# A hybrid block on one core: residual sum, router norm and logits of the mixer moved into the mixer loop

## The chip, the cores and the metric

One core of a Trainium2 chip runs the whole program. The metric is the device time of one execution in microseconds. The kernel before took 1963.41 us, the median of three runs (1954.38 to 1964.32).

## The reference

The block takes `x` of 2 x 2048 tokens with 256 features, in float32, and computes

```python
x = x + mamba2_mixer(layernorm(x))      # W_in, conv of 4 taps, SSD scan of 8 heads x 64, gate, RMS norm, W_out
x = moe(layernorm(x)) + x               # router: 8 experts, best 2; each 256 -> 2 x 512 -> 256
x = x + attention(...)                  # LayerNorm, qkv, softmax, w_out
x = moe(layernorm(x)) + x
```

The attention couples only the two batch rows at one position, so that it runs over tokens in chunks. What matters here lies between the mixer and the first experts: `x + mixer`, the layer norm of that sum (mean and 1/sqrt of the variance over 256 features), the router's logits (norm times an 8 x 256 matrix), the best two of 8 experts with their softmax weights, and the lists of tokens by expert.

## The kernel before

Tokens are cut into 16 chunks (`NC`) of 128 positions, and a chunk holds both batch rows, `q = 2c + b` with `b` 0 or 1. `X` holds the whole input in the on-chip memory, `KEEP` takes the mixer's outputs, `W1` the first weights of the eight experts; while the mixer runs, `W1` also holds the mixer's own operands (the low parts of its inputs lie where experts 0 to 3 will). Products are split in a high and a low part, three matmuls for one (L227 to L229).

The program is written out by engine, each with its own stream, and order between them is kept by semaphores. The streams meet at `barrier`. They are: load and first norm; `mixer` (L1038 for VectorE, L1352 for ScalarE, L1756 for TensorE), an iteration of which handles chunk `c` and prepares chunk `n = c + 1`; the router; the experts (71 tiles of 128 tokens); the attention; the router again; the experts again.

In the mixer's iteration TensorE makes the input products of the next chunk (`xbc`), ScalarE moves them out of their banks and signals `taken` (L1299), VectorE runs the convolution's taps on them (L973), masks the decays (L988), spreads `dt` (L1034), TensorE multiplies inside the chunk (`within`, L1732), transposes the output (`y_back`, L1744), makes the decay products of the next chunk (L1710) and multiplies with `W_out` (`mix_out`); ScalarE takes exponentials of the decays (L1310), rounds the transposed outputs (L1318), applies silu to the gate (L1336). VectorE's last operation of an iteration is `rest(c, 1)`, L1028. GpSimd scales states and prepares inputs.

After the loop come a barrier and the router's first part. VectorE turns the sums of squares into `RST2` with a square root on ScalarE (`root`), adds `KEEP * RST2` to `X` for all 32 pieces (`residual`, L1085, with statistics L1090), forms mean and 1/sqrt in two halves (`rstd_steps`), and writes normed rows (`norm_dve`, L319) into four buffers; SyncE stores each of them to the rows in DRAM (`norm_sp`, L370), TensorE transposes them (L342) and multiplies with the router's weights (L351) into bank 2, ScalarE copies between the two (L333). The sum itself is stored by two DMAs. ScalarE's queue issues the loads of W2, of the eight W1 and of the bias B2 after the barrier (L556 to L562), and rounds W2 (`round_w2`, L548) in the midst of the norm; VectorE subtracts the rounded part (`rest_w2`, L553). Then `route_dve` (L429 to L539) does all of the choice and the lists, with small matmuls (L586 to L594); SyncE loads B1 into `X` once that is stored, and stores the weights. A barrier, and the experts start with a gather by GpSimd (L623) and a transpose (L642).

The attention of this kernel has its router's norm in its loop: `spreads` and `scales` on VectorE (L1126 to L1158, 1/sqrt by an integer start and three Newton steps), `next_normed`, `next_transposed` and `logits` on ScalarE (L1427, L1434, L1438) and TensorE (L1871, L1878), `store_chunk` on SyncE. After it, `route_dve` comes first and `rest_w2` behind it.

Of the kernel before, what the change touches and what calls it, by code (L numbers as in the profile page):

```python
# [12 lines left out]
P = 128  # L13
# [34 lines left out]
def hybrid_block(nc: bass.Bass, u, w_in, conv_w, conv_b, dt_bias, a_log, d_skip, norm_w, w_mix_out,  # L48
# [8 lines left out]
    with ctx:  # L57
# [95 lines left out]
        stored_x, zeroed = [sem(f"stored_x{b}") for b in range(2)], sem("zeroed")  # L153
# [43 lines left out]

        SP_ = [ACC.rearrange("p m b t -> p (m b t)")[:, i * 256:(i + 1) * 256] for i in range(6)]
# [86 lines left out]
        class Norm:  # L285
# [3 lines left out]
            def __init__(self, tag, xnb, xt, w8, mean, rstd, keep, store):  # L289
                self.xn, self.tr, self.xt, self.pj = (  # L290
                    sem(f"{n}_{tag}") for n in ("normed", "transposed", "xt_ready", "projected"))
                if keep:
                    self.kept = sem(f"kept_{tag}")
                self.st = [sem(f"normed_stored{s}_{tag}") for s in range(4 if store else 0)]
                self.xnb, self.xT, self.w8, self.mean, self.rstd = xnb, xt, w8, mean, rstd
                self.keep, self.store = keep, store
# [14 lines left out]
        def norm_dve(dve, N, between=()):  # L311
            def body(i, s):
                c = 4 * i + s
                need(dve, N.tr, c - 3)
                if N.store:
                    need(dve, N.st[s], 16 * i)
# [7 lines left out]
        def norm_act(act, N, between=()):  # L324
            def body(i, s):
                c = 4 * i + s
                need(act, N.pj, c - 1)
                if N.keep:
                    need(act, N.kept, c - 1)
                act.wait_ge(N.tr, c + 1)  # L330
                if N.keep:
                    act.activation(XHI[:, ds(2 * c, 2), :], BK[s % 2][:, :].rearrange("p (b d) -> p b d", b=2), ACT.Copy)
                act.activation(N.xT[:, s % 2], BK[s % 2][:, :], ACT.Copy).then_inc(N.xt, 1)  # L333
            chunks(act, body, between)
# [29 lines left out]
        def norm_sp(sp, N, between=()):  # L364
            rows = xn_dram[0:NTOK].rearrange("(b l) d -> b l d", b=2)

            def body(i, s):
                c = 4 * i + s
                sp.wait_ge(N.xn, c + 1)
                sp.dma_start(rows[:, ds(c * P, P), 0:D].rearrange("b p d -> p b d"),  # L370
                             N.xnb[:, s].rearrange("p (b d) -> p b d", b=2)).then_inc(N.st[s], 16)
            chunks(sp, body, between)
            for s in range(4):
                sp.wait_ge(N.st[s], 16 * (NC // 4))

        wdt = WIN[:, :, DI + CONV:DI + CONV + H]
        norm_a = Norm("a", XNB0, XT0, wdt, MEAN, RSTD, True, False)
# [6 lines left out]
            "xtr", "xs", "xdt", "xdec", "dx", "square")}  # L384
# [36 lines left out]
        norm_f = Norm("f", G["XNB"], G["XT"], wr8, MEAN, RSTD, False, True)  # L421

        def route_dve(dve, st, f, logits, rows_stored):

# [4 lines left out]
            st(dve.tensor_tensor(v3(sc), v3(logits), repeat(ROUTE_B[:, 0:E], NQ), ALU.add))  # L429
# [129 lines left out]
        def load_w1(eng, first):  # L559
            for e in range(first, E):  # L560
                eng.dma_start(W1v[:, e], w1[e].rearrange("(k p) n -> p k n", p=P)).then_inc(loaded_w1, 16)
# [6 lines left out]
        def route_sp(sp, f):  # L568

            if f == 0:  # L570
                for b in range(2):
                    sp.wait_ge(stored_x[b], 16)
            else:
                sp.wait_ge(A["sum_stored"], 16 * NC)
# [257 lines left out]
        def _(sp):  # L832
# [12 lines left out]
            barrier(sp)  # L845
            barrier(sp)

            def store_x(dst, n):
                for b in range(2):
                    sp.dma_start(dst[b * L:(b + 1) * L, :].rearrange("(c p) d -> p c d", p=P),  # L850
                                 Xv.rearrange("p (c b) d -> p c b d", b=2)[:, :, b, :]).then_inc(stored_x[b], 16)
            def store_sum():
                sp.wait_ge(root_ready, 4)
                store_x(acc_dram, 0)
            norm_sp(sp, norm_f, [lambda: None, store_sum])
# [4 lines left out]
            sums, rows = (d[0:NTOK].rearrange("(b l) d -> b l d", b=2) for d in (acc_dram, xn_dram))  # L860
# [29 lines left out]
            load_w1(sp, E - 1)  # L890
            route_sp(sp, 1)
# [5 lines left out]
        def _(dve):  # L897
# [139 lines left out]

            def mixer(c, n):  # L1038
# [28 lines left out]
                if c is not None:  # L1067
                    rest(c, 1)
                st.clear()
            mixer(None, 0)  # L1070
            mixer(0, 1)
            with dve.Fori(1, NC - 1) as c:
                mixer(c, c + 1)
            mixer(NC - 1, None)
            barrier(dve)


            st(dve.tensor_scalar(VARE[:, :], SS, 1.0 / DI, EPS, ALU.mult, ALU.add))
            st.after()
            root(dve, st, 2, VARE, RST2)  # L1080
            st.clear()
            def residual(lo, hi):

                with dve.Fori(lo, hi) as i:
                    added = [st(dve.scalar_tensor_tensor(Xv[:, ds(4 * i + j, 1), :], KEEPv[:, ds(4 * i + j, 1), :],  # L1085
                                                         RST2[:, ds(4 * i + j, 1)], Xv[:, ds(4 * i + j, 1), :],
                                                         ALU.mult, ALU.add)) for j in range(4)]
                    for j in range(4):
                        st.after(added[j])
                        st(dve.bn_stats(STv[:, ds(4 * i + j, 1), :], Xv[:, ds(4 * i + j, 1), :]))  # L1090
                    st.clear()


            first, second = slice(0, NQ // 2), slice(NQ // 2, NQ)
            residual(0, 4)
            rstd_steps(dve, st, 3, first)
            st.clear()

            def second_half():
                residual(6, 8)  # L1100
                rstd_steps(dve, st, 4, second)
                st.clear()

            norm_dve(dve, norm_f, [lambda: residual(4, 6), second_half])
            rest_w2(dve, 0)
            dve.wait_ge(norm_f.pj, NC)

            def rows_stored():
                for stored in norm_f.st:
                    dve.wait_ge(stored, 16 * (NC // 4))  # L1110
            route_dve(dve, st, 0, BK[2][:, 0:NQ * E], rows_stored)
# [151 lines left out]
            route_dve(dve, st, 1, LOGITS, lambda: dve.wait_ge(A["rows_stored"], 16 * NC))  # L1263
# [7 lines left out]
        def _(act):  # L1271
# [79 lines left out]

            def mixer(c, n):  # L1352
                last_out = not (c is None or isinstance(c, int) and c == 0)
                if n is not None:
                    pre(n, (lambda: po_out(c - 1, 1)) if last_out else (lambda: None))
                if c is not None:
# [8 lines left out]
                    zs(c, 1)  # L1365
                    yt(c, 0)
# [3 lines left out]
                if c is not None:  # L1370
                    po_out(c, 0)
                    yt(c, 1)
# [5 lines left out]
            with act.Fori(1, NC - 1) as c:  # L1378
# [3 lines left out]
            po_out(NC - 1, 1)  # L1382
            barrier(act)
            load_w2(act, 0)
            act_root(act, 2)
            load_w1(act, 0)
            act_root(act, 3, slice(0, NQ // 2))
            norm_act(act, norm_f, [lambda: None, lambda: act_root(act, 4, slice(NQ // 2, NQ)),
# [587 lines left out]
```

## Time and profile before

| what | value |
|---|---|
| median of 3 runs | 1963.41 us (1954.38 to 1964.32) |
| profiled execution, its own time | 1965.26 us |
| span of that execution | 1963.5 us |
| TensorE busy | 1714.9 us, 87% |
| VectorE busy | 1275.2 us, 65% |
| ScalarE busy | 780.6 us, 40% |
| GpSimd busy | 675.1 us, 34% |
| mean granted clock of TensorE | 0.919 |
| DMA | 100.02 MB |

Times in the profile count from the span's start. The granted clock is a share of 2.4 GHz; 0.5 is the level of 1.2 GHz. "Idle before" in a row names what ended the idle time of that engine ahead of the group. DVE is VectorE, ACT ScalarE, PE TensorE, POOL GpSimd, SP SyncE; a q behind the name is the engine's instruction queue.

### The profile page before, as it was taken

Reading aid. Unit: us, or ns where it says so; the run is one execution under the profiler, and the core shown is the slowest. Engines: PE = TensorE matmul, PEld = TensorE weight load, DVE = VectorE, ACT = ScalarE, POOL = GpSimd, SP = SyncE. Lnnn points to the kernel's source line nnn. Section 1 sums busy time; section 2 is a strip of 40 time slices with the busy share of each in tenths; the row PEclk is TensorE's granted clock in tenths of the full one; section 3 lists DMA queues with packets and bytes.
Section 4 is the critical chain, followed back from the end, with each engine's and each line's share of the span. In section 5 each row is a group of like instructions: output and inputs, shape, how many; then the busy total and the mean of one; then the engine's idle time right before and its main releaser. Section 6 shows DMA issues by size and latency. Waiting matters only on the chain. (4 is left out here: it accounts for less than half of the span.)

```text
span 1963.5 us, 33484 instructions
## 1 busy us (share of the span) xinstructions
PE 1714.9 (87%) x9112; PEld 1295.0 (66%) x9113; DVE 1275.2 (65%) x2718; ACT 780.6 (40%) x1560; POOL 675.1 (34%) x788
## 2 busy tenths in 40 slices
PE   3789999999846499999999199999994699999997
PEld 3777877877736366666666188888884466666664
DVE  5377676676665756666666267777767666666664
ACT  2478667767623022222222244444533122222221
POOL 2232233233210045555554322221210255555553
PEclk9999889988865599999999699999996699999999
DMA  4000000000068023223322501100006133323322
GB/s 142 1 1 1 0 0 0 0 0 0 0 230 293 20 44 49 46 46 49 49 46 44 168 6 33 43 32 21 22 27 236 20 49 49 46 47 49 49 45 37
DMA packets 80085, 100.02 MB, mean 51 GB/s; under 512 B 17936, under 2 KB 71440, under 8 KB 79536
## 3 DMA queue, kind: packets, MB, share of 16 engines
q0 software_dynamic: 27408, 38.22, 12.2%
q1 hardware_dynamic: 43312, 42.47, 6.5%
q10 hardware_dynamic: 9328, 18.88, 2.6%
q8 instruction: 18, 0.29, 0.1%
q14 instruction: 19, 0.16, 0.0%
HBM read 63.50 MB, written 36.05 MB: 51 GB/s over the span
## 5 line engine op out<-in xcount | busy, mean ns | idle before, releaser
L654 PE MATMUL BK<-W,KEEP 128*128 x1136 | 546.0, 604 | 2.4 <-ACT KEEP L680 2.4
L654 PEld LDWEIGHTS BK<-W,KEEP 128*128 128x128 f32 x1136 | 195.7, 192 | 152.9 <-issue 146.7
L689 ACT ACTIVATE HIDDEN_HI<-BK 128x512 fp32r<-128x512 f32 x142 | 84.8, 597 | 468.3 <-PE BK L664 468.3
L973 DVE SCALAR_TENSOR_TENSOR PHASE<-PHASE 128x256 f32<-128x256 f32 x288 | 134.0, 532 | 103.2 <-ACT PHASE L1299 103.2
L621 POOL COPY IDC<-IDX 128x1 int32 (+1 forms) x142 | 103.7, 730 | 218.6 <-SPq L146 199.3
L227 PE MATMUL BK<-W_HI,HIDDEN_HI 128*128 x568 | 171.6, 302 | 3.4 <-DVE HIDDEN_LO L754 3.4
L229 PE MATMUL BK<-W_HI,HIDDEN_LO 128*128 x568 | 159.5, 281 | 0.0
L228 PE MATMUL BK<-W_LO,HIDDEN_HI 128*128 x568 | 159.3, 280 | 0.0
L623 POOL DMA_INDIRECT KEEP<-xn_dram,IDC x142 | 143.3, 1009 | 41.5 <-POOL IDC L621 41.5
L696 DVE COPY GATE<-KEEP 128x1 f32 x142 | 21.9, 154 | 192.3 <-PE BK L654 192.3
L705 DVE TENSOR_TENSOR KEEP<-BK,X 128x512 f32<-128x512 f32 x142 | 98.3, 692 | 70.2 <-PE BK L654 70.2
L1585 POOL TENSOR_TENSOR PHASE<-PHASE 128x512 f32<-128x512 f32 x32 | 41.5, 1295 | 255.7 <-ACT PHASE L1345 255.7
L680 ACT ACTIVATE KEEP<-BK 128x256 f32<-128x256 f32 x142 | 54.8, 386 | 184.1 <-PE BK L642 184.1
L634 POOL DMA_INDIRECT out<-KEEP,IDC x71 | 114.0, 1606 | 37.2 <-POOL IDC L632 37.2
L634 POOL DMA_INDIRECT acc_dram<-KEEP,IDC x71 | 113.1, 1594 | 35.5 <-POOL IDC L632 35.5
L1624 POOL TENSOR_TENSOR KEEP<-KEEP,PHASE 128x512 f32<-128x512 f32 x32 | 40.0, 1250 | 246.5 <-PE BK L1831 245.1
L664 PEld LDWEIGHTS BK<-CST,KEEP 128*128 128x128 f32 x568 | 70.9, 141 | 74.5 <-issue 74.5
L632 POOL COPY IDC<-IDX 128x1 int32 (+1 forms) x142 | 25.8, 181 | 266.7 <-DVE KEEP L718 261.8
L710 DVE SCALAR_TENSOR_TENSOR KEEP<-KEEP,GATE 128x512 f32<-128x512 f32 x142 | 106.7, 751 | 12.8
L227 PE MATMUL BK<-ATT_W_HI,ATT_X_HI 128*128 128x512 f32 x256 | 104.9, 410 | 10.0 <-POOL ATT_X_LO L1617 10.0
L701 DVE TENSOR_TENSOR HIDDEN_LO<-BK,HIDDEN_HI 128x512 fp32r<-128x512 f32 x140 | 96.8, 692 | 21.5 <-ACT HIDDEN_HI L689 12.9
L227 PEld LDWEIGHTS BK<-W_HI,HIDDEN_HI 128*128 128x128 f32 x568 | 107.2, 189 | 5.4 <-issue 5.4
(283 smaller groups left out, 4410.5 us busy)
## 6 DMA issues: line engine op xcount, KB each, us to landing
W<-in_w ACTq DMA_DIRECT2D x8, 1024.0 KB, 16.7
xn_dram<-KEEP SPq DMA_DIRECT2D x32, 256.0 KB, 2.2
X<-in_b SPq DMA_DIRECT2D x2, 4096.0 KB, 16.0
X<-in_u SPq DMA_DIRECT2D x2, 2048.0 KB, 12.5
PHASE<-in_w ACTq DMA_DIRECT2D x1, 4096.0 KB, 14.3
acc_dram<-X SPq DMA_DIRECT2D x2, 2048.0 KB, 10.4
X<-acc_dram SPq DMA_DIRECT2D x16, 256.0 KB, 5.3
out<-X SPq DMA_DIRECT2D x16, 256.0 KB, 2.1
```

What stands on the lines that cost most here:

```text
L227: pe.matmul(out, hi, w_hi, start=start, stop=False)
L228: pe.matmul(out, hi, w_lo, start=False, stop=False)
L229: return pe.matmul(out, lo, w_hi, start=False, stop=stop)
L621: st(eng.tensor_copy(IDC[:, p:p + 1], IDX[:, ds(t, 1)]))
L623: eng.indirect_dma_start(out=XG[:, p, :], out_offset=None, in_=xn_dram, in_offset=bass.IndirectOffsetOnAxis(ap=IDC[:, p:p + 1], axis=0)).t ...
L634: eng.indirect_dma_start(out=acc, out_offset=bass.IndirectOffsetOnAxis(ap=IDC[:, 2 + p:3 + p], axis=0), in_=YO[:, p, :], in_offset=None, c ...
L654: i = eng.matmul(BK[2 * p + n][:, :], XTF[:, p, k, :], W1v[:, ds(e, 1), k, n * HF:(n + 1) * HF], start=k == 0, stop=k == KD - 1)
L689: eng.activation(HTH[:, p], BK[5][:, :], ACT.Copy).then_inc(r["hth"], 1)
L701: eng.tensor_tensor(HTL[:, 1 - p], BK[5][:, :], HTH[:, 1 - p].bitcast(f32), ALU.subtract).then_inc(r["ht"], 1)
L705: eng.tensor_tensor(HB[:, p], BK[2 * p + 1][:, :], B1[:, ds(e, 1), HF:2 * HF], ALU.add).then_inc(r["hb"], 1)
L710: eng.scalar_tensor_tensor(HB[:, p], HB[:, p], GATE[:, p:p + 1], HA[:, p], ALU.mult, ALU.mult).then_inc(r["gated"], 1)
L973: ins = dve.scalar_tensor_tensor(ACC[:, m], XB[:, m, :, s:s + P], CW[:, m, s:s + 1], ACC[:, m], ALU.mult, ALU.add)
```

## The change

The mixer's iteration `c` gets a last step on VectorE (`sums`), which adds the mixer's output of chunk `c - 1` to `X`, takes its statistics, and forms mean and 1/sqrt of chunk `c - 2`, with the attention's steps in place of ScalarE's square root. From iteration 3 on, ScalarE norms the rows of chunk `c - 3` into one buffer, TensorE transposes them into the gate's bank, ScalarE copies them, TensorE makes the logits, and ScalarE copies these into a spare end of `KEEP`. SyncE stores sum and rows of each chunk, and loads W1 of experts 0 to 3 where the mixer's inputs have been used up. Iterations 1 and 2 are written out, as 0 was; the loop proper runs from 3 to 14. Behind it the last three chunks are done one by one. `residual`, `rstd_steps` for the second norm, `norm_f` and `norm_sp` are gone. After the barrier SyncE issues W2, W1 of experts 4 to 7 and B2, `route_dve` starts at once, its first addition in two parts, and `rest_w2` follows it. `load_w1` now loads one expert. The second router changes only in the shape of its logits.

```diff
@@ SyncE, after the first barrier
+            for c in range(NC):
+                store_sum(c)
+                store_rows(c)
+                if c % 4 == 0:
+                    sp.wait_ge(M["xbc"], 3 * (c + 4))
+                    sp.wait_ge(M["xts"], c + 4)
+                    load_w1(sp, c // 4)
             barrier(sp)
-            norm_sp(sp, norm_f, [lambda: None, store_sum])
+            load_w2(sp, 0)
+            sp.wait_ge(M["rows_stored"], 16 * NC)
+            for e in range(4, E):
+                load_w1(sp, e)
+            load_b2(sp)
             route_sp(sp, 0)
@@ VectorE
+            def rsqrt4():
+                bits = LNP4.bitcast(i32)
+                st(dve.tensor_single_scalar(bits, LN4.bitcast(i32), 1, ALU.arith_shift_right))
+                st.after()
+                st(dve.tensor_scalar(bits, bits, -1.0, RSQRT_BITS, ALU.mult, ALU.add))
+                for n in range(3):
+                    st.after()
+                    st(dve.tensor_tensor(LNT4, LNP4, LNP4, ALU.mult))
+                    st.after()
+                    st(dve.scalar_tensor_tensor(LNT4, LNT4, -0.5, LN4, ALU.mult, ALU.mult))
+                    st.after()
+                    if n < 2:
+                        st(dve.scalar_tensor_tensor(LNP4, LNT4, 1.5, LNP4, ALU.add, ALU.mult))
+
+            def sums(c):
+                summed, normed = not isinstance(c, int) or c <= NC, not isinstance(c, int) or c >= 2
+                if summed:
+                    dve.wait_ge(M["square"], 2 * c)
+                    st(dve.tensor_scalar(LN4[:, 0:2], SS[:, ds(2 * c - 2, 2)], 1.0 / DI, EPS, ALU.mult, ALU.add))
+                if normed:
+                    dve.wait_ge(M["sum"], c - 1)
+                    st(dve.tensor_scalar(LN4[:, 2:4], LNV2[:, :, 1], EPS, None, ALU.add))
+                st.after()
+                rsqrt4()
...
+                if summed:
+                    st.after()
+                    dve.wait_ge(M["po_out"], 2 * c)
+                    for b in range(2):
+                        q = 2 * c - 2 + b
+                        st(dve.scalar_tensor_tensor(Xv[:, ds(q, 1), :], KEEPv[:, ds(q, 1), :], RST2[:, ds(q, 1)],
+                                                    Xv[:, ds(q, 1), :], ALU.mult, ALU.add))
+                    st.after()
+                    for b in range(2):
+                        st(dve.bn_stats(LNS2[:, b], Xv[:, ds(2 * c - 2 + b, 1), :]))
+                    st.after()
+                    st(dve.bn_aggr(LNV2[:, 0], LNS2[:, 0]))
+                    dve.bn_aggr(LNV2[:, 1], LNS2[:, 1]).then_inc(M["sum"], 1)
@@ VectorE, end of an iteration, and after the loop
                     rest(c, 1)
+                    if not (isinstance(c, int) and c == 0):
+                        sums(c)
...
+            sums(NC)
+            sums(NC + 1)
             barrier(dve)
...
-            norm_dve(dve, norm_f, [lambda: residual(4, 6), second_half])
+            dve.wait_ge(M["logits_out"], NC)
+            route_dve(dve, st, 0, [lv[:, :, 2 * D - (2 - b) * E:2 * D - (1 - b) * E] for b in range(2)], lambda: None)
             rest_w2(dve, 0)
@@ ScalarE, in an iteration and after the loop
                     zs(c, 1)
+                    if third:
+                        next_normed(c - 3)
+                        next_transposed(c - 3, 7)
                     yt(c, 0)
...
                     po_out(c, 0)
+                    if third:
+                        logits(c - 3, 7)
                     yt(c, 1)
...
+            for k in range(NC - 3, NC):
+                next_normed(k)
+                next_transposed(k, 5 + k % 2 * 2)
+                logits(k, 5 + k % 2 * 2)
             barrier(act)
@@ TensorE, in an iteration
                     within(c, 1)
+                    if third:
+                        next_transposed(c - 3, 7, 2 * c + 2)
                     y_back(c, 0)
                 if n is not None:
                     decay(n, 0)
                 if c is not None:
                     mix_out(c, 0)
+                    if third:
+                        logits(c - 3, 7)
                     y_back(c, 1)
```

## Rows read from the trace of the kernel before

**Rows 1.** Windows: us, busy (count) of PE, PEld, DVE, ACT, POOL; clock, DMA share, GB/s.

```profile
300.00:350.00 50.00, 45.87 (x276) 37.85 (x275) 33.85 (x54) 35.05 (x77) 17.38 (x18) 0.90 0.00 0
550.00:600.00 50.00, 21.55 (x101) 20.46 (x102) 29.44 (x90) 7.85 (x15) 0.00 (x0) 0.54 0.83 309
```

**Rows 2.** Timeline, mixer's end to first expert, TensorE, then VectorE: start, us, idle before.

```profile
557.33 0.41 PE L229 MATMUL BK<-MIX_OUT_HI,MIX_YT_LO 128*128 128x256 f32 x1
...
680.77 0.69 PE L642 MATMUL BK<-CST,KEEP 128*128 128x128 f32 x2 [5.31 <-DMA KEEP<-xn_dram,IDC]
...
554.07 0.69 DVE L1028 TENSOR_TENSOR MIX_YT_LO<-BK,MIX_YT_HI 128x512 fp32r<-128x512 f32 x1 [2.53 <-ACT MIX_YT_HI L1318]
...
562.05 1.67 DVE L1085 SCALAR_TENSOR_TENSOR X<-KEEP,RST,X  x4 [0.51 <-DVE RST L261]
...
625.65 8.90 DVE L553 TENSOR_TENSOR W_LO<-PHASE,W_HI 128x2048 fp32r<-128x2048 f32 x4
636.03 0.42 DVE L429 TENSOR_TENSOR KEEP<-BK,ROUTE_B 128x256 f32<-128x256 f32 x1 [1.48 <-PE BK L351]
```

**Rows 3.** Timeline of VectorE in the mixer loop: the last L1028 and the taps behind it.

```profile
326.56 0.68 DVE L1028 TENSOR_TENSOR MIX_YT_LO<-BK,MIX_YT_HI 128x512 fp32r<-128x512 f32 x1
333.72 2.46 DVE L973 SCALAR_TENSOR_TENSOR PHASE<-PHASE 128x256 f32<-128x256 f32 x4 [6.47 <-ACT PHASE L1299]
...
507.48 2.46 DVE L973 SCALAR_TENSOR_TENSOR PHASE<-PHASE 128x256 f32<-128x256 f32 x4 [6.47 <-ACT PHASE L1299]
```

**Rows 4.** Waits from 220 to 500 us: us in total, times, longest.

```profile
DVE PHASE L973 <- ACT PHASE L1299: 58.3, 9, 6.5
...
ACT MIX_YT_HI L1318 <- PE BK L1744: 37.5, 10, 4.3
...
PE BK L1732 <- DVE PHASE L1034: 16.3, 10, 1.6
```

**Rows 5.** Timeline of ScalarE in the loop: the load before the decays.

```profile
321.95 1.28 ACT L1310 ACT_TABLE_LOAD   x1 [1.17 <-PE BK L1710]
```

**Rows 6.** Timeline of VectorE and ScalarE at the end of the attention.

```profile
1485.31 0.75 DVE L1126 BATCH_NORM_STATS2 PHASE<-X 128x6 f32<-128x256 f32 x2
...
1488.87 0.16 DVE L1158 SCALAR_TENSOR_TENSOR KEEP<-PHASE,KEEP 128x4 f32<-128x4 f32 x1
...
1489.07 1.09 ACT L1427 ACTIVATE KEEP<-X,KEEP 128x256 f32<-128x256 f32 x2 [2.18 <-DVE KEEP L1158]
...
1493.92 0.18 ACT L1438 ACTIVATE PHASE<-BK 128x16 f32<-128x16 f32 x1 [1.96 <-PE BK L1878]
```

**Rows 7.** Timeline of TensorE in the attention: transposes and logits, each with its successor.

```profile
1467.66 0.60 PE L1871 MATMUL BK<-CST,KEEP 128*128 128x128 f32 x4
1468.02 0.36 PE L227 MATMUL BK<-ATT_W_HI,ATT_O_HI 128*128 128x256 f32 x1
...
1472.34 0.95 PE L1878 MATMUL BK<-WR,KEEP 128*128 128x8 f32 x8
1473.15 1.07 PE L1831 MATMUL BK<-CST,KEEP 128*128 128x128 f32 x8
```

**Rows 8.** Timeline of the second routing: its start, and the first transpose of the experts.

```profile
1494.21 0.42 DVE L429 TENSOR_TENSOR KEEP<-PHASE,ROUTE_B 128x256 f32<-128x256 f32 x1 [5.18 <-POOLq L146]
...
1547.43 0.69 PE L642 MATMUL BK<-CST,KEEP 128*128 128x128 f32 x2 [13.72 <-DMA KEEP<-xn_dram,IDC]
```

**Rows 9.** The queue of SyncE in that stage, its last issues.

```profile
1503.52 19.38 SPq L578 DMA_DIRECT2D xn_dram<-KEEP  x2
```

**Rows 10.** Windows of three iterations, and the first one's L1732.

```profile
135.10:161.60 26.50, 25.20 (x174) 21.04 (x171) 20.07 (x34) 20.92 (x46) 9.33 (x9) 1.00 0.00 1
305.59:333.72 28.13, 26.06 (x170) 22.33 (x170) 20.32 (x34) 20.88 (x46) 8.82 (x9) 0.94 0.00 0
333.72:363.51 29.79, 27.72 (x170) 23.40 (x170) 20.46 (x35) 20.88 (x46) 8.56 (x9) 0.89 0.00 0
...
139.42 1.97 PE L1732 MATMUL BK<-PHASE,W 128*128 128x64 f32 x16 [0.45 <-DVE PHASE L1034]
```

More of the change, by code:

```diff
@@ L362, in norm_pe @@
             project(NC // 4 - 1, 3)
[L364 to L374, printed above, removed]
         wdt = WIN[:, :, DI + CONV:DI + CONV + H]
-        norm_a = Norm("a", XNB0, XT0, wdt, MEAN, RSTD, True, False)
+        norm_a = Norm("a", XNB0, XT0, wdt, MEAN, RSTD)
         wr8 = WR[:, :].rearrange("p (k n) -> p k n", k=KD)
@@ L383, in hybrid_block @@
             "decay", "masked", "y2", "st", "y1", "y2_read", "y1_read", "st_read", "y", "scaled", "ytr", "yth", "yt", "po", "po_out",
[L384 removed]
+            "xtr", "xs", "xdt", "xdec", "dx", "square", "ln", "sum", "xn", "xn_tr", "xn_t", "logits", "logits_out",
+            "sum_stored", "rows_stored")}
         ROUTE = {n: sem(f"route_{n}") for n in (
@@ L1377, in _ @@
             mixer(0, 1)
-            with act.Fori(1, NC - 1) as c:
+            mixer(1, 2)
+            mixer(2, 3)
+            with act.Fori(3, NC - 1) as c:
                 mixer(c, c + 1)
@@ L1755, in mix_out, with next_transposed, logits @@
                 i.then_inc(M["po"], 1)
+            def next_transposed(k, bank, zs=None):
+                if zs is not None:
+                    pe.wait_ge(M["zs"], zs)
+                pe.wait_ge(M["xn"], k + 1)
+                for j in range(2 * KD):
+                    i = pe.transpose(BK[bank][:, j * P:(j + 1) * P], XN0[:, j // KD, (j % KD) * P:(j % KD + 1) * P], ident)
+                i.then_inc(M["xn_tr"], 1)
+            def logits(k, bank):
+                pe.wait_ge(M["xn_t"], k + 1)
+                for b in range(2):
+                    for j in range(KD):
+                        n = b * KD + j
+                        i = pe.matmul(BK[bank][:, b * E:(b + 1) * E], XNT0[:, n * P:(n + 1) * P] if n < 3 else XNT1, wr8[:, j, :], start=j == 0, stop=j == KD - 1)
+                i.then_inc(M["logits"], 1)
             def mixer(c, n):
+                third = c is not None and (not isinstance(c, int) or c >= 3)
                 if n is not None:
@@ L1784, in _ @@
             mixer(0, 1)
-            with pe.Fori(1, NC - 1) as c:
+            mixer(1, 2)
+            mixer(2, 3)
+            with pe.Fori(3, NC - 1) as c:
                 mixer(c, c + 1)
```

147 lines of the change are left out of this document (82 added, 65 removed).

## The prediction, as written before the changed kernel was run

> **What bounds the kernel now.** I read the busy time by stage first, then the timelines of TensorE and VectorE around the step that moves, then the waits of the mixer loop, and last the end of the attention, where this kernel already does in its loop what the change brings to the mixer.
>
> In the mixer loop TensorE is busy 45.9 of 50 us at a mean clock of 0.90, with no DMA. From 550 to 600 it is busy 21.6 us at about the half clock, while the DMA engines move 309 GB/s [rows 1]. So there is a stage between loop and experts that no compute engine fills: from the last matmul of the mixer (557.33) to the first transpose of the experts (680.77), 123.4 us. VectorE's routing starts at 636.03; what stands before it is the residual sum, the norm, its rows and logits, and the rounding of W2 (625.65 to 634.55) [rows 2].
>
> In the loop an iteration is a ring. VectorE starts its taps when ScalarE has emptied the input banks (333.72, after an idle time of 6.47 us) [rows 3]; from 220 to 500 us that wait is 58.3 us in nine iterations. TensorE waits 1.6 us in each for VectorE's L1034 before it starts `within` (L1732), and ScalarE 3.75 us (37.5 in ten) for TensorE's L1744 [rows 4]. The ring is taps, mask and L1034 on VectorE, then TensorE from L1732 to the end of the decay products, then ScalarE, whose table load at 321.95 starts as those end [rows 5] and which works on till 333.7, when the taps start. What is put on TensorE between L1732 and L1710, or on ScalarE between 321.95 and 333.7, lengthens the iteration. VectorE has its hole before the taps, TensorE 1.6 us before L1732, ScalarE over 3 us before L1318.
>
> **The change, part by part.** *VectorE in the loop (`sums`).* The attention's twin is two bn_stats, two bn_aggr and fourteen operations on 2 to 6 columns; from the start of L1126 (1485.31) to the end of L1158 (1489.03) it takes 3.7 us [rows 6]. `sums` has one small operation more (0.1) and two residual sums (half of 1.67 for four, 0.85 [rows 2]): 4.7 us. It stands after the last L1028, which ends at 327.24, in the hole before 333.72 [rows 3], so it costs nothing, with 1.8 us to spare. What it waits for (`square` and `po_out` of the chunk before) is half an iteration old. With the cover gone it would cost up to 4.7 us in each of 14 iterations, 66 us.
>
> *TensorE.* Four transposes before `y_back(c, 0)`: in the attention 0.36 us from their start to that of the next instruction [rows 7], here about 0.4; they stand on the ring. The normed rows that they wait for are ready, since ScalarE makes them in its hole after `zs(c, 1)`. Eight instructions of logits take 0.81 us from start to start [rows 7]. They stand behind the decay products, off the ring, but ahead of `y_back(c, 1)`, the next input products and `x_back`: all of these come 1.2 us later. ScalarE's `xs` waits some 0.5 us for that, and the wait of 1.6 us before L1732 takes up what is left [rows 4].
>
> *ScalarE.* Norming two rows (1.09 us [rows 6]) and two copies lie in the hole before L1318; `yt` behind them comes 0.5 us later, of which 0.4 is TensorE's own delay. The copy of the logits, 0.18 us [rows 6], lies on the ring. So an iteration grows by 0.4 + 0.2 = 0.6 us, and the twelve iterations of the loop proper (3 to 14) by 7.2. Bounds: 0.2 an iteration (the copy alone, if the transposes fall where another engine is late) and 1.5 (both TensorE steps and copies in full).
>
> *SyncE.* 32 stores of 256 KB and four loads of 1 MB go into a loop whose DMA engines are idle [rows 1]. Behind a load in the queue stands only the next store, due an iteration later; rows wait only for the store of an iteration ago. Nothing.
>
> *The end of the loop.* Chunks 13 to 15 are still to do. The last L1028 (554.07) [rows 2] comes 1.9 us later: 0.7 for transposes and copies ahead of `yt(15, 0)`, 1.2 for logits at a clock between the levels; it ends at 556.6. `sums(15)` takes 4.7, to 561.3. Then three chunks follow one after another, since ScalarE copies the logits of one before it norms the next. The twin takes 5.03 us at the half clock, from L1427 (1489.07) to the end of L1438 (1494.10) [rows 6]; 5.3 with the copy in two parts. VectorE is ahead: `sums(16)` ends at 566.0, `sums(17)` at 568.6. 561.3 + 15.9 = 577.2: there routing starts, not at 636.03: 58.8 us won. Bounds: 3.3 us earlier if VectorE alone set it, 4 later if a chunk also waited for the store of the one before.
>
> *Routing.* The rounding of W2 moves behind the routing, as in the second router. There it is 53.2 us from L429 (1494.21) to the first transpose (1547.43) [rows 8], here 44.7 (636.03 to 680.77 [rows 2]): 8.5 us given back, close to the 8.9 of L553.
>
> *Transfers.* After the loop 13 MB are left (W2, four experts, B2, B1). The second router moves 10 MB, and SyncE's last issues, held up behind them, end at 1522.9, 28.7 us after its start [rows 8, 9]. By that pace 13 MB need 37 us, at the 309 GB/s of [rows 1] 42; both end before the rounding does (about 50). Nothing.
>
> **The sum.** 7.2 - 58.8 + 8.5 = -43.1 us. The profiled execution took 1965.26 us (its span 1963.5): 1922.2. The median of the runs shown, 1963.41, lies 1.85 lower: 1920.
>
> **Rivals.**
> *The clock stays up.* Iterations differ by their stretch at 1.2 GHz: 28.13 us at a mean of 0.94, 29.79 at 0.89, and the loop's first 26.50 at 1.00, whose wait before L1732 was only 0.45 us [rows 10]. If the added TensorE work shortened that wait so far that the clock no more fell, an iteration would be 27.1 us in place of 28.8 (from 161.60 to 507.48 by twelve [rows 3, 10]): 12 x -1.7 = -20.6 instead of +7.2, and the time 1892. For it: 0.2 to 0.5 us of the wait go. Against: by my reckoning 1.1 us and more stay, and at 1.6 it fell each time. The Trainium skill's page "TensorE: Matmul & The Clock Gate" (section "What's actually happening") has a gate that passes half the pulses after idleness and all of them once the array is busy; by that rule added matmuls help, and the iteration at 1.00 agrees.
>
> *The clock stays down longer.* Short and long iterations alternate now; with another length they need not. If all were long: 29.79 + 0.6 = 30.4, 12 x 1.6 = 18.7 in place of 7.2, 1932. If all were short, 1912.
>
> *Slower than before: `sums` on the ring.* If its chain of dependent small operations took more than the hole of 6.5 us, the taps would start late, and all behind them. Each us over the hole then costs 14; it takes over 3 us, that is a `sums` of over 9.5, to lose all that is won. With 4 us over, 56 us: 1976. Against it: that is twice the twin's pace. For it: 1.8 us to spare is not much.
>
> *The step does not win what it says.* If the transfers left after the loop set the start of the experts, say at two thirds of the second router's pace, 55 us against 50: 5 us lost, 1925.
>
> **How the numbers follow.** Forecast (ring as reckoned, clock as now) 0.62; clock up 0.16; clock down longer 0.14; transfers 0.04; `sums` on the ring 0.04. The predicted time is the first, 1920. The range goes from near the clock-up case to past the all-long one: 1896 to 1935. Faster by over 0.5% (10 us, about what this kernel's measurement can tell): 0.93; within that 0.03; slower 0.04.
>
> **What would show it.** Right: iterations of 28.7 and 30.4 us, `sums` ending over 1 us before the taps; routing at about 584 us (577 + 7); the first expert 53 us after it; no wait for DMA between. Wrong: iterations of 27 us at clock 1.00, or all over 30; taps that follow bn_aggr without a gap; three chunks at the end that take more than 16 us; a barrier before the experts that waits for SyncE.

## The result, and the profile after

The changed kernel takes 1887.67 us (median of 4 runs, 1887.28 to 1891.96), the kernel before 1961.29 in the same session (4 runs, 1954.38 to 1964.32): a ratio of 0.963, 95% interval 0.960 to 0.966. The profiled execution is the longest of the four, 1891.96 us with a span of 1890.2; the one of before had 1963.5. The forecast was 1920, range 1896 to 1935: the sign is right, the time is 32 us off and outside the range.

Windows of the changed kernel (columns as in [rows 1]):

```profile
300.00:350.00 50.00, 47.86 (x347) 42.23 (x347) 43.24 (x104) 42.46 (x95) 16.33 (x17) 1.00 0.13 42
550.00:600.00 50.00, 18.89 (x75) 16.80 (x75) 45.56 (x87) 9.20 (x7) 0.00 (x0) 0.50 0.77 276
```

The first row answers to the first of [rows 1]: VectorE has gone from 33.9 to 43.2 busy us and ScalarE from 35.1 to 42.5, and still the loop is faster. The granted clock, 0.90 before, is 1.00.

From the last L1030 of the mixer to the first transpose of the experts, timeline of the changed kernel (start, us, what it waited for), VectorE, ScalarE, TensorE:

```profile
531.07 0.69 DVE L1030 TENSOR_TENSOR MIX_YT_LO<-BK,MIX_YT_HI 128x512 fp32r<-128x512 f32 x1 [4.32 <-ACT MIX_YT_HI L1350]
...
551.79 0.50 DVE L419 TENSOR_TENSOR KEEP<-KEEP,ROUTE_B 128x128 f32<-128x128 f32 x2 [8.13 <-POOLq L146]
...
592.75 8.90 DVE L544 TENSOR_TENSOR W_LO<-PHASE,W_HI 128x2048 fp32r<-128x2048 f32 x4
...
536.38 1.09 ACT L1393 ACTIVATE W<-X,MEAN,RSTD 128x256 f32<-128x256 f32 x2 [1.21 <-DVE STATS L1089]
...
541.35 0.18 ACT L1406 ACTIVATE KEEP<-BK 128x16 f32<-128x16 f32 x1 [1.96 <-PE BK L1837]
...
551.50 0.18 ACT L1406 ACTIVATE KEEP<-BK 128x16 f32<-128x16 f32 x1 [1.97 <-PE BK L1837]
...
605.00 0.69 PE L630 MATMUL BK<-CST,KEEP 128*128 128x128 f32 x2 [13.63 <-DMA KEEP<-xn_dram,IDC]
```

These answer to [rows 2]. The three chunks at the end take 15.30 us from 536.38 to 551.68; routing starts at 551.79 (636.03 before), the experts at 605.00 (680.77 before), 53.21 us behind the routing, with the rounding of W2 now between.

Where the 75.8 us between the two first transposes are, by the start of each chunk's first mask instruction on VectorE (L988, now L990): the loop, from chunk 0 to chunk 15, takes 427.43 us before (110.97 to 538.40) and 401.37 after (111.86 to 513.23), 26.1 less; the loop starts 0.9 later. From chunk 15's mask to the routing it is 97.63 us before and 38.56 after, 59.1 less; from there to the experts 44.74 and 53.21, 8.5 more. -26.1 + 0.9 - 59.1 + 8.5 = -75.8. Of these 2.5 us are missing in the span (-73.3). They come between the first transpose of the experts and the second routing, in code that wasn't changed: 813.44 us before and 816.21 after. It looks like more than one execution's accident: the three runs below that are built on the kernel before have 812.9 to 814.5 us there, and the four built on the changed kernel that leave this stretch and the routing ahead of it as they are have 814.6 to 815.5. In the attention the step from one chunk's statistics on VectorE to the next is some 21.85 us in the first group and 21.94 in the second. What makes it so stays open.

So the end of the loop came out as reckoned, and the loop itself didn't. Its turn in the changed kernel, `sums` and the taps of the next chunk on VectorE:

```profile
289.24 0.69 DVE L1030 TENSOR_TENSOR MIX_YT_LO<-BK,MIX_YT_HI 128x512 fp32r<-128x512 f32 x1
289.84 0.17 DVE L1060 TENSOR_SCALAR STATS<-PHASE 128x2 f32 x1
...
294.77 0.15 DVE L1089 BATCH_NORM_AGGREGATE STATS<-STATS 128x2 f32<-128x6 f32 x1
296.35 1.68 DVE L975 SCALAR_TENSOR_TENSOR PHASE<-PHASE 128x256 f32<-128x256 f32 x4 [1.43 <-ACT PHASE L1331]
```

`sums` runs from 289.84 to 294.92, 5.1 us, and 1.43 us of VectorE's idle time of 6.47 [rows 3] are left. But the taps take 1.68 us where they took 2.46. The waits of the changed kernel from 220 to 500 us (us in total, times, longest) against [rows 4]:

```profile
DVE PHASE L975 <- ACT PHASE L1331: 14.4, 10, 1.4
...
PE BK L1798 <- issue: 9.8, 11, 0.9
ACT PHASE L1376 <- PE BK L1758: 7.8, 10, 0.8
```

TensorE's wait for VectorE's product with dt (1.6 us in each iteration before, ahead of `within` of the first sequence) is gone. The 0.9 us that stand ahead of L1798 (`within`, L1732 before) belong to the second sequence and have no releaser. ScalarE now waits 0.8 us for `x_back` (L1758), where it waited for nothing. One turn of each kernel shows what that does. Before, timeline:

```profile
333.68 0.28 ACT L1344 ACTIVATE PHASE<-BK 128x128 f32<-128x128 f32 x1
...
334.71 1.19 POOL L1585 TENSOR_TENSOR PHASE<-PHASE 128x512 f32<-128x512 f32 x1 [15.46 <-ACT PHASE L1345]
...
337.24 1.39 DVE L1034 TENSOR_TENSOR PHASE<-PHASE 128x512 f32<-128x512 f32 x1
...
338.77 3.15 PE L1732 MATMUL BK<-PHASE,W 128*128 128x64 f32 x16 [1.63 <-DVE PHASE L1034]
```

and windows of the same iteration, cut just behind TensorE's wait:

```profile
336.00:339.00 3.00, 1.32 (x4) 0.55 (x5) 3.00 (x4) 2.97 (x8) 3.00 (x3) 1.00 0.00 0
339.00:342.00 3.00, 3.00 (x17) 3.00 (x17) 2.30 (x5) 2.90 (x8) 1.98 (x2) 0.55 0.00 0
342.00:345.50 3.50, 3.50 (x8) 2.40 (x8) 3.40 (x6) 0.74 (x2) 0.00 (x0) 0.50 0.00 0
345.50:363.51 18.01, 17.78 (x134) 16.04 (x133) 9.49 (x20) 12.95 (x28) 2.29 (x4) 0.98 0.00 0
```

TensorE is busy 1.32 of 3 us at the full clock, and then works without a gap at the half clock, from 339.4 to 346.1. In the short iteration before it the half clock lasts from 312.0 to 315.4.

The changed kernel, the same places:

```profile
323.30 1.67 DVE L975 SCALAR_TENSOR_TENSOR PHASE<-PHASE 128x256 f32<-128x256 f32 x4 [1.43 <-ACT PHASE L1331]
...
324.06 0.28 ACT L1376 ACTIVATE PHASE<-BK 128x128 f32<-128x128 f32 x1 [0.79 <-PE BK L1758]
...
324.89 1.21 DVE L990 TENSOR_TENSOR W<-W,BK 128x1024 f32<-128x1024 f32 x1
...
325.08 1.04 POOL L1649 TENSOR_TENSOR PHASE<-PHASE 128x512 f32<-128x512 f32 x1 [17.50 <-ACT PHASE L1377]
...
326.02 0.68 DVE L1036 TENSOR_TENSOR PHASE<-PHASE 128x512 f32<-128x512 f32 x1
...
327.21 1.89 PE L1798 MATMUL BK<-PHASE,W 128*128 128x64 f32 x16
```

Count from the first tap. Before, ScalarE copies `xs` as the taps start (333.72), GpSimd's product starts 1.0 us behind the first tap and lies beside the taps: 2.46 us. In the changed kernel the copy comes 0.8 us behind the first tap, GpSimd starts 1.8 us behind it, when the taps are over: 1.67 us. The product with dt has 0.68 in place of 1.39. `within` starts 3.9 us behind the first tap in place of 5.05, and takes 1.9 us at the full clock in place of 3.15 (2.1 to 3.4 in the other iterations of the kernel before from 190 us on, by how much of it falls into the slow stretch). Two successive iterations of the changed kernel, windows; the last two of [rows 10] had 28.13 and 29.79 us, while here all ten between 217.07 and 486.62 are alike:

```profile
297.95:324.89 26.94, 25.68 (x183) 22.21 (x182) 23.44 (x56) 22.43 (x51) 9.12 (x9) 1.00 0.19 58
324.89:351.85 26.96, 25.72 (x183) 22.22 (x182) 23.45 (x57) 22.47 (x51) 9.09 (x9) 1.00 0.06 19
```

Two things are thus mixed, the clock and the meeting of GpSimd with VectorE, and three parts of the change could be what does it: `sums`, TensorE's added work, or ScalarE's. The runs take them apart.

### The profile page after: what moved, and what is told of

It reads as the page before. It is cut to its first block and busy times, and to the rows that moved or that the text cites. A ratio compares the mean times of both kernels' runs of the same rounds, so it can differ in the third digit from the quotient of the medians.

```text
span 1890.2 us, 33640 instructions
## 1 busy us (share of the span) xinstructions
PE 1673.1 (89%) x9112; PEld 1259.1 (67%) x9113; DVE 1289.4 (68%) x2938; ACT 795.8 (42%) x1620; POOL 679.8 (36%) x788
## 5 line engine op out<-in xcount | busy, mean ns | idle before, releaser
L975 DVE SCALAR_TENSOR_TENSOR PHASE<-PHASE 128x256 f32<-128x256 f32 x288 | 124.9, 500 | 38.0 <-ACT PHASE L1331 38.0
L1649 POOL TENSOR_TENSOR PHASE<-PHASE 128x512 f32<-128x512 f32 x32 | 34.3, 1072 | 277.5 <-ACT PHASE L1377 277.4
## 6 DMA issues: line engine op xcount, KB each, us to landing
PHASE<-in_w SPq DMA_DIRECT2D x2, 4096.0 KB, 14.7
```

The costliest lines, as they stand in the source:

```text
L975: ins = dve.scalar_tensor_tensor(ACC[:, m], XB[:, m, :, s:s + P], CW[:, m, s:s + 1], ACC[:, m], ALU.mult, ALU.add)
```

## The experiments

Iterations are given as the distance between the first mask instructions of successive chunks. The kernel before alternates between 28.13 and 29.79, a mean of 28.96. In the session of the first four runs the kernel before had a median of 1964.42 us.

**`sums` alone (x1_sums_only).** The changed kernel, the third step only for the last three chunks; the rows of the others are stored without the norm, their logits are left out, and the counts that the waits ask for are changed to fit:

```diff
-                third = c is not None and (not isinstance(c, int) or c >= 3)
+                third = False
```

> The changed kernel with the third steps of chunks 0 to 12 (norm on ScalarE, transposes, logits and their copies) left out of the loop; their rows in memory get the residual sum instead, and the logits of these chunks aren't computed. VectorE's `sums`, the stores and the half of W1 stay in the loop, chunks 13 to 15 are done behind it. Theory A (TensorE's work and ScalarE's copies at the turn of the iteration keep the two engines that share a path apart): without the third steps ScalarE's copies of xs are again ready before the taps end, the taps go back from 1.67 to 2.46 us and the copy with dt from 0.68 to 1.39, TensorE waits again some 1.6 us ahead of `within`, the clock falls in some iterations, and an iteration takes 28 to 29 us: about 1887.7 + 13 x 1.5 = 1907, from 1900 to 1915. Theory B (VectorE's longer way through `sums` alone moves the loop into the better order; iterations 1 and 2 of the changed kernel, with `sums` and without the third steps, took 26.08 and 25.88 us): iterations of 25.9 us, some 1 us below the changed kernel's 26.96, in all about 1887.7 - 13 = 1875.

Measured: 1915.12 us. Windows of two iterations:

```profile
302.20:330.33 28.13, 26.08 (x173) 22.42 (x172) 24.48 (x56) 20.86 (x45) 9.07 (x10) 0.94 0.05 19
331.27:361.02 29.75, 27.72 (x171) 23.68 (x171) 24.59 (x56) 20.85 (x47) 8.50 (x10) 0.89 0.05 18
```

To 0.05 us these are the two iterations of the kernel before, and TensorE's wait for the product with dt is back (14.7 us in 9). So `sums`, 5 us of VectorE in each iteration, costs nothing, as forecast, and gains nothing inside the loop: theory B is false there. Its grounds, the iterations 1 and 2 that are written out, are a case of their own. Here too they take 25.79 and 25.88 us, GpSimd starts 1.5 us behind the first tap and the taps take 1.67; the first pass in the loop has 1.04 and 2.46. Writing the code out thus moves GpSimd against the taps as well. Whether the kernel before, written out, would gain in this way no run tests. The loss against the changed kernel is 27.5 us where theory A had 19, since I took 1.5 us an iteration for 2.0.

**TensorE's added work alone (x4_te_work).** The kernel before, with

```diff
                     within(c, 1)
+                    pe.wait_ge(M["zs"], 2 * c + 2)
+                    for j in range(4):
+                        pe.transpose(BK[7][:, j * P:(j + 1) * P], CST[:, C_ONE:C_ONE + P], ident)
                     y_back(c, 0)
...
                     mix_out(c, 0)
+                    for j in range(4):
+                        pe.matmul(BK[7][:, (j // 2) * E:(j // 2 + 1) * E], CST[:, C_ONE:C_ONE + P], wr8[:, j % 2, :],
+                                  start=j % 2 == 0, stop=j % 2 == 1)
                     y_back(c, 1)
```

> The kernel before with the TensorE instructions of the third step alone in the loop: four 128x128 transposes ahead of the product with the old state of the first sequence and four matmuls of 8 columns ahead of that of the second, on constants, their results used by nothing; no `sums`, no normed rows, no stores. Theory A and theory C both have the loop gain here if TensorE's work is what does it (1.1 us of TensorE's work at a place where ScalarE then waits for it, so GpSimd starts later; and less idle time of TensorE): iterations near 27 us, 1961 - 14 x 1.8 = 1936. Theory B (VectorE's `sums` is what does it): iterations of 28.8 us or up to 0.6 more, 1961 to 1970.

Measured: 1940.41 us, ratio 0.990 (0.987 to 0.993). Timeline and, below it, a window:

```profile
323.51 1.67 DVE L973 SCALAR_TENSOR_TENSOR PHASE<-PHASE 128x256 f32<-128x256 f32 x4 [6.36 <-ACT PHASE L1299]
...
324.33 0.28 ACT L1344 ACTIVATE PHASE<-BK 128x128 f32<-128x128 f32 x1 [0.85 <-PE BK L1692]
...
325.35 1.04 POOL L1585 TENSOR_TENSOR PHASE<-PHASE 128x512 f32<-128x512 f32 x1 [17.50 <-ACT PHASE L1345]
```

```profile
325.10:352.00 26.90, 25.69 (x183) 22.20 (x182) 19.33 (x35) 20.86 (x46) 9.02 (x9) 1.00 0.00 0
```

Useless instructions, and the kernel before gets 24 us faster, iteration for iteration what the changed one has (26.90 against 26.96). TensorE's added work is enough for the loop's gain. Which of its two parts does it, the transposes or the logits ahead of `x_back`, the runs don't separate. This run also splits the total: against this kernel the change is worth 1940.41 - 1887.67 = 52.7 us, and that is the end of the loop and the routing, which the forecast had at 58.8 - 8.5 = 50.3.

**The clock alone (x5_filler).** The added work does two things: it fills idle time of TensorE, and it makes ScalarE's copies late. Here the idle time alone is filled; GpSimd keeps its place:

```diff
                     increment(c, 0)
+                    pe.wait_ge(M["zs"], 2 * c + 1)
+                    for j in range(6):
+                        pe.matmul(BK[7][:, :].rearrange("p (h i) -> p h i", h=4), identb,
+                                  maskb.unsqueeze(1).broadcast_to([P, 4, P]), start=True, stop=True)
                     within(c, 0)
```

> The kernel before with six matmuls of 128x512 in bf16 (results used by nothing) just ahead of `within` of the first sequence, where TensorE waited 1.63 us for VectorE's product with dt; nothing else is changed, so GpSimd and VectorE stand to each other as before. Theory C (the clock alone): the idle time is filled, the granted clock stays 1.00 through the loop, and iterations take 28.1 us or less instead of 28.8 (every second one 29.8): 1961 - 7 x 1.65 = 1949 or below. Theory A: the clock is only part of it; taps and product with dt keep 2.46 and 1.39 us, an iteration stays at 28 us, and the total is near 1950, well above the 1887.7 + 59 + 6 of a full gain in the loop (1935). If the clock is not what costs the second kind of iteration, 1961 or, where the six matmuls outlast the wait, up to 1970.

Measured: 1945.08 us, ratio 0.992 (0.989 to 0.994). Timeline, then a window:

```profile
327.02 2.46 DVE L973 SCALAR_TENSOR_TENSOR PHASE<-PHASE 128x256 f32<-128x256 f32 x4 [6.19 <-ACT PHASE L1299]
...
328.04 1.15 POOL L1585 TENSOR_TENSOR PHASE<-PHASE 128x512 f32<-128x512 f32 x1 [15.49 <-ACT PHASE L1345]
...
330.28 1.46 PE L1774 MATMUL BK<-CST 128*128 128x512 bf16 x6
...
330.53 1.39 DVE L1034 TENSOR_TENSOR PHASE<-PHASE 128x512 f32<-128x512 f32 x1
...
332.07 1.97 PE L1732 MATMUL BK<-PHASE,W 128*128 128x64 f32 x16 [0.34 <-DVE PHASE L1034]
```

```profile
329.40:356.61 27.21, 26.18 (x177) 21.62 (x177) 20.80 (x36) 20.86 (x47) 9.46 (x10) 1.00 0.00 0
```

VectorE and GpSimd still meet (2.46 and 1.39), the clock is 1.00, and every iteration takes 27.21 us, 1.75 less than the mean of before: that is what the clock alone gives. `within` lasts 1.97 us in place of 3.15, though six matmuls of 1.46 us stand ahead of it. The total is the one of theory C (1949 or below); I had expected iterations of 28 us.

**GpSimd later, nothing else (x3_xs_later).** The kernel before, with

```diff
+                    act.activation(W1[:, at_w1 + 6 * D:at_w1 + 6 * D + 512], CST[:, 0:512], ACT.Copy)
                     xs(c, 0)
```

> The kernel before with one more ScalarE activation of 128x512 (about 0.6 us, its output is used by nothing) ahead of the copies of xs of the first sequence, so that GpSimd starts on them 0.6 us later. Theory A (VectorE's taps and copy with dt are lengthened by 1.5 us where GpSimd's two products run beside them): GpSimd starts at 1.6 instead of 1.0 us behind the first tap, the four taps take 1.7 to 1.9 us instead of 2.46, TensorE's wait ahead of `within` shrinks, and iterations go from a mean of 28.8 towards 27: a total of 1935 to 1950 against 1961. Theory C (only TensorE's own added work matters, by keeping the clock up): no gain, 0.6 us a iteration more on ScalarE is hidden or costs up to 0.6 x 14 = 8 us: 1961 to 1970.

Measured: 1931.58 us, ratio 0.985 (0.981 to 0.989). Timeline, then a window:

```profile
319.78 0.69 ACT L1359 ACTIVATE W<-CST 128x512 f32<-128x512 f32 x1
319.99 1.67 DVE L973 SCALAR_TENSOR_TENSOR PHASE<-PHASE 128x256 f32<-128x256 f32 x4 [6.19 <-ACT PHASE L1299]
...
321.39 1.18 POOL L1586 TENSOR_TENSOR PHASE<-PHASE 128x512 f32<-128x512 f32 x1 [15.87 <-ACT PHASE L1345]
...
322.71 1.40 DVE L1034 TENSOR_TENSOR PHASE<-PHASE 128x512 f32<-128x512 f32 x1
...
324.26 1.97 PE L1733 MATMUL BK<-PHASE,W 128*128 128x64 f32 x16 [0.45 <-DVE PHASE L1034]
```

```profile
321.58:348.00 26.42, 25.04 (x172) 20.96 (x171) 20.00 (x35) 21.26 (x47) 9.46 (x10) 1.00 0.00 0
```

One activation that does nothing is worth 33 us, 9 more than the TensorE work, and beat theory A's own 1935 to 1950. GpSimd starts 1.4 us behind the first tap in place of 1.0, and the taps have 1.67 us. TensorE's wait falls to 0.45 us, as in the loop's first iteration of before [rows 10], and with it the clock stays at 1.00, with no work added to TensorE. (The wait falls by more than the 0.8 us of the taps, because TensorE itself now waits 0.48 us for GpSimd's product, where it waited 0.18, and is there later.) Against the filler the difference is 27.21 - 26.42 = 0.79 us, just what the four taps lose beside GpSimd (2.46 - 1.67). The product with dt still meets GpSimd (1.40).

**`sums` with the same activation (x9_sums_xs_later).** Kernel x1_sums_only with the line above.

> The kernel with `sums` alone in the loop (third steps of chunks 0 to 12 left out as in x1_sums_only, their logits not computed) and one more ScalarE activation of 128x512 ahead of the copies of xs, its output used by nothing. x1_sums_only alternated between iterations of 28.13 and 29.77 us and took 1915.1. Theory A (the order of GpSimd's products against VectorE's taps and the wait of TensorE that comes of it cost the rest, and `sums` is hidden in VectorE's waits of 6 us): taps of 1.67 us, granted clock 1.00, iterations of 26.4 us as in the kernel before with the same activation; 1915.1 - 13 x 2.55 = 1882. Then the third step costs 26.96 - 26.42 = 0.54 us an iteration. Rival (with `sums` VectorE is late enough that delaying xs does nothing or costs): 26.9 us or more, 1888 or above.

Measured: 1884.48 us, and the same iteration, with `sums` in it:

```profile
318.73:345.15 26.42, 25.04 (x172) 20.95 (x171) 24.14 (x57) 21.27 (x47) 9.47 (x10) 1.00 0.06 20
```

So `sums` is free in this order too, with the stores of sum and rows beside it. Against this kernel the changed one takes 26.96 - 26.42 = 0.54 us more an iteration. But the two orders are not the same: the product with dt takes 1.41 us here and 0.68 there. Cut the iteration in two, at `within` of the first sequence:

| kernel | first tap to `within` | `within` to the next first tap |
|---|---|---|
| before, short and long iteration | 5.05 | 23.08 and 24.74 |
| x5_filler | 5.05 | 22.15 |
| x3_xs_later, x9_sums_xs_later | 4.27 | 22.15 |
| x4_te_work | 3.97 | 22.94 |
| changed | 3.91 | 23.04 |

The second column shows the clock (23.91 on average to 22.15, 1.76 us) and the third step, which costs 0.89 us there, 0.79 of it by TensorE's part alone. The first column shows the meeting: 0.78 us without it on the taps, another 0.36 in the changed kernel. 1.76 + 1.14 - 0.89 = 2.0 us, the loop's gain in an iteration.

**W1 behind the loop (x6_w1_behind).** The change's loads taken out of the loop again:

```diff
-                if c % 4 == 0:
-                    sp.wait_ge(M["xbc"], 3 * (c + 4))
-                    sp.wait_ge(M["xts"], c + 4)
-                    load_w1(sp, c // 4)
...
-            for e in range(4, E):
+            for e in range(E):
```

> The changed kernel with all eight parts of W1 issued behind the loop instead of four in it. In the changed kernel 8 MB go out behind the loop and the store of the routing weights lands 37.4 us after the routing starts, with the experts 53.2 us after it. Theory A (slack of 15.8 us, four more parts of 1 MB at the same 224 GB/s are 18.7 us): the weights land some 56 us after the start, 3 us too late, and the total is 1887.7 + 3 = 1891, loop iterations stay at 26.96. Rival (the queue isn't in order of need, or transfers in the loop cost the loop something): transfers hidden anyway or the loop faster by 0.1 us an iteration, 1884 to 1888.

Measured: 1887.5 us, as the changed kernel. Queue of SyncE and TensorE's first transposes:

```profile
573.04 26.58 SPq L566 DMA_DIRECT2D xn_dram<-KEEP  x2
...
606.28 0.69 PE L630 MATMUL BK<-CST,KEEP 128*128 128x128 f32 x2 [15.00 <-DMA KEEP<-xn_dram,IDC]
```

The last issue ends at 599.6, 48 us behind the start of the routing and not 56. The pace is the same in both kernels, 0.35 MB a us: 17 MB are behind the loop here and 13 in the changed kernel (W2, four of W1, B2, B1), where my expectation counted 8 and so had the pace too low. The experts start 1.3 us later, and no total shows it; iterations stay at 26.96. That half of W1 comes in the loop is worth nothing that these runs can tell.

**The rounding behind the barrier (x7_rest_behind).** The changed kernel, with this for both routers:

```diff
-            rest_w2(dve, 0)
             barrier(dve)
+            rest_w2(dve, 0)
```

> The changed kernel with the four subtractions that make the low parts of W2 (8.9 us on VectorE) put behind the barrier that ends the routing, in both routers, so that GpSimd's first gather and TensorE's first transposes and matmuls run beside them. Theory A (in the changed kernel they stand on the path from the routing to the first expert, twice): VectorE's first expert instruction had to wait for gather, transposes and matmul anyhow, so at most that part is hidden: from a first transposes to VectorE's first sum it is a few us, a gain of 3 to 8.6 us in each router, 1887.7 - 2 x 6 = 1876, between 1870 and 1882. Rival (VectorE is busy 8.9 us while the experts' first tile needs it, so the time is only moved from one side of the barrier to the other): 1885 to 1888.

Measured: 1874.25 us (ratio to before 0.955, 0.952 to 0.959), 13.4 less than the changed kernel. From the start of the routing to the experts' first transpose the traces have 46.3 us in place of 53.2 in the first router and 46.4 in place of 53.4 in the second. Timeline, VectorE and TensorE:

```profile
589.58 8.90 DVE L544 TENSOR_TENSOR W_LO<-PHASE,W_HI 128x2048 fp32r<-128x2048 f32 x4 [0.21 <-SPq L146]
599.86 0.15 DVE L684 COPY GATE<-KEEP 128x1 f32 x1 [1.38 <-PE BK L642]
...
594.62 0.69 PE L630 MATMUL BK<-CST,KEEP 128*128 128x128 f32 x2 [6.72 <-DMA KEEP<-xn_dram,IDC]
```

Gather and first transposes now run under the four subtractions, and VectorE even waits 1.38 us behind them for the first sum. Most of the 8.5 us that the change gave back in the first router are won again. (The changed kernel was not run beside the runs x6 to x11; x6_w1_behind, which was run beside x7 to x9 and has its iterations, took 1887.5 us.)

**The loop written out (x8_unrolled).** `with ....Fori(3, NC - 1) as c:` made a plain `for` on all four engines (on GpSimd from 1).

> The changed kernel with the loop over chunks 3 to 14 written out on all four engines instead of run as a loop; nothing else changes. In the changed kernel iterations 1 and 2, written out and without the third step, took 26.08 and 25.87 us; the kernel before with xs delayed, in the loop and without the third step, took 26.42. Theory A (a pass of the loop has about 0.5 us of its own where it branches): iterations go from 26.96 to about 26.4, 1887.7 - 12 x 0.5 = 1882. Rival (the written-out code costs as much in fetching instructions, or the loop's turn is hidden): 1886 to 1890, or slower.

Measured: 1884.46 us, 3.2 less than the changed kernel. Iterations take 26.59 us in place of 26.96; a pass of the loop costs 0.37, not 0.5, and the last, chunk 14 to 15, takes 27.60 in place of 26.61, which takes one us back.

**Both (x10_both)** and **the rounding one place later (x11_rest_later)**, the latter behind `dve_hidden(0, 0, None)` in `experts`.

> Both gains together: the changed kernel with the low parts of W2 made behind the barrier in both routers (x7_rest_behind: 1874.25) and the loop over the chunks written out on all four engines (x8_unrolled: 1884.46, iterations of 26.59 us). Theory A (they act in different stretches, so they add): 1874.25 - (1887.6 - 1884.5) = 1871, from 1868 to 1873. Rival (written-out code is fetched slower somewhere behind the loop, or the turn that the loop ends in eats it): 1874 or above.

> As x10_both, but the four subtractions stand behind VectorE's work on the first tile of the experts instead of ahead of it, in both routers. In x7_rest_behind the experts started 6.9 us earlier than in the changed kernel and 2 x 6.7 = 13.4 us of the total went; of the 8.9 us some 2 are then still on the path. Theory A: VectorE's first tile goes ahead and TensorE's transposes and the second tile's matmuls run beside the subtractions, which the product of the first tile with W2 needs only later: 1 to 2 us less in each router, 1871 - 3 = 1868. Rival (the second tile's sums on VectorE and the rest that the first product needs are behind the subtractions in either order): 1871 as x10_both.

Measured: 1869.44 us for both together (ratio to before 0.954, 0.950 to 0.958), the fastest of all and as forecast (1868 to 1873): the two gains add. The later place takes 1882.0, 12.6 us more, which neither theory had (1868 or 1871). Its trace, TensorE at the first product with W2:

```profile
608.28 0.57 PE L234 MATMUL BK<-W_HI,HIDDEN_HI 128*128 x1 [6.76 <-DVE HIDDEN_LO L689]
```

The subtractions then stand ahead of the second tile's sums and of the low part of the hidden values, for which TensorE waits 6.8 us. Ahead of the first tile they fill a hole; behind it they make one.

## Why the prediction was wrong

- **`sums` at nothing: right.** 5.1 us for 4.7, 1.4 us to spare for 1.8 (the 5.1 us and the wait of 1.43 above), free in both orders of the loop.
- **The loop term, +7.2: wrong, and this alone decides.** From chunk 0 to chunk 15 the loop gave -26.1, so 33 us of the miss lie in the loop, about all that the forecast missed (32). The twelve iterations that the term counts, chunk 3 to chunk 15, gave -23.4 (346.26 to 322.86 us), 30.6 from the +7.2; the other 2.7 lie in the three iterations ahead of them, two of them written out anew, which the forecast put at nothing. The step put the 1.2 us by which `x_back` comes later against TensorE's wait and wrote that 1.1 us and more of that wait would stay. It counted what the delay does to TensorE and ScalarE and left out who is released by ScalarE's `xs`: GpSimd. Started 0.8 us later relative to the taps, it no more lies beside them, the way from the first tap to `within` is 1.14 us shorter (5.05 to 3.91), and the wait is gone altogether. With the wait the half clock went, worth 1.76 us an iteration. The direction in which the wait moved was right; the size was not.
- **The rival "the clock stays up", at 0.16, is the one that came, with half of the mechanism.** It gave iterations of 27.1 and 1892 us; measured 26.96 and 1887.67. The clock is 1.76 us of the gain and the meeting 1.14, which the rival doesn't name. Its number comes near because it started from the loop's first iteration, 26.50 us, whose taps already lay clear of GpSimd: that is luck. I held against it that 1.1 us of the wait would stay, from the same faulty reckoning. The first iteration of [rows 10], 26.50 us with a wait of 0.45, was the place to look: GpSimd starts there at 136.69, 1.6 us behind the first tap, and the taps take 1.68 us. That is what sets the wait, as x3_xs_later shows.
- **0.6 us an iteration for the third step: near in the sum** (0.54), less so in its terms. Behind `within` it costs 0.89 us. TensorE's part alone is 0.79 there, for 0.4: the step laid the transposes on the ring and the logits off it. ScalarE's copies add 0.1, for 0.2, and 0.36 us come back ahead of `within`.
- **The end of the loop, -58.8: right** (-59.1). Last L1030 2.2 us later in its iteration for 1.9; three chunks 15.3 us for 15.9; `sums` there 4.7 (531.68 to 536.34), as reckoned.
- **Routing, +8.5: right** (+8.5).
- **Transfers and stores at nothing: right**, and x6_w1_behind and x9_sums_xs_later bear it out. SyncE's last issues end at 589.1, 37.3 us behind the start of the routing, for 37.
- **The range** reached up to 1935 for the rival of a clock that stays down, and down only to 1896, four us above the 1892 of the rival that came. With a term whose sign hung on one wait of 1.6 us, 1892 had to be inside.

## What to carry to other kernels

Where a TensorE-bound loop waits in each iteration for a product of VectorE, look at which engine works beside VectorE at that moment, and from when: moving GpSimd's start by 0.4 us was worth 33 us here, and useless matmuls in the hole 19, at another place 24. Before pricing a delay, follow it to every engine that it releases, not only to the one that waits longest. And a block that another engine needs only later (the rounding of W2) belongs in the hole behind a barrier that others fill with a gather, not ahead of that barrier and not one step too late.

## What the runs showed of the hardware

**VectorE beside GpSimd.** Four taps take 1.67 us alone and 2.46 beside GpSimd's product, the first product with dt of an iteration 0.68 and 1.39 to 1.41; the mask instruction, one of whose inputs lies in PSUM, has 1.20 to 1.22 in all kernels, and the four products and sums of 128x512 with an input in PSUM stay at 0.67 to 0.69 us before and after. The Trainium skill's page "SBUF — State Buffer" (section "SBUF: two separate sides") has the two engines share a port pair as an exclusive lock, taken by a VectorE instruction with two SBUF inputs against a GpSimd one that reads SBUF. The trace agrees: only the instructions with both inputs in SBUF grow. GpSimd's product itself is 1.04 us at its shortest and up to 1.54 beside such instructions.

**TensorE's clock.** With a wait of 1.63 us ahead of `within` in each iteration the granted clock is 0.89 to 0.94 over an iteration, and `within` takes 2.1 to 3.4 us; with 0.45 us of wait, or with the same wait filled by matmuls that nobody uses, it is 1.00 and `within` takes 1.97. The fall costs 1.75 us an iteration on average (0.9 in the short, 2.6 in the long ones), more than the wait that brings it.

**The alternation.** 28.13 and 29.79 us in turn, to 0.02 us from one pair to the next, came back in a kernel with 5 us more of VectorE work. The traced execution of each shows it. It need not be so in every execution: others of the kernel before are 6 to 14 us shorter, at a mean clock of 0.924 to 0.930 for 0.919, and what decides between short and long is not shown.
